# Score tiles in threes instead of twos in an exact second pass, and four lead-ins reordered

### What does this kernel compute?

```python
def fq_sym(x):                       # q, k, v
    delta = max(max(abs(x)), 1e-8) / 127
    return clip(round(x / delta), -128, 127) * delta

def fq_zero(w):                      # probabilities
    delta = max(max(w), 1e-8) / 255
    return clip(round(w / delta), 0, 255) * delta

def attention(x, ctx, Wq, Wk, Wv, Wo, bo, heads):      # second layer
    q, k, v = fq_sym(x @ Wq), fq_sym(ctx @ Wk), fq_sym(ctx @ Wv)   # then split by head
    scores = einsum('bhnd,bhmd->bhnm', q, k) * dh ** -0.5
    w = fq_zero(softmax(scores))
    return merge_heads(einsum('bhnm,bhmd->bhnd', w, v)) @ Wo + bo

def block(x, ctx):                   # both layers; the first has no rounding
    x = x + attention(ln1(x), ln1(x))
    x = x + attention(ln2(x), ctx)
    return x + geglu(ln3(x))
```

### What was edited?

In the second pass a unit is three score tiles over three PSUM banks. Two units are in PSUM (before: three of two tiles), two in `exps` (three), six in `probs` (eight); a unit now runs across the border of a group, and the products of four tiles follow three units behind. Four lead-ins are reordered:

- Second pass: the shifts of the first group are moved from `shift_rows` to `q_stack` directly, the others through DRAM as before. The load of the second stack is issued in this stage instead of at the end of the first pass, and `shift_rows` lies in two slots of `probs`.
- First layer's self-attention: the ring's first slot of `k_stack` is set first and its loads wait only for that; half of its keys are loaded from ScalarE's queue.
- First layer's cross-attention: the first of three slots is cleared, loaded and selected ahead of the other two.
- Opening: the context's first two weights are loaded and split, and the context turned, ahead of the projections' own weights; the value tiles are cleared only beside their 16 columns, and earlier.

Core of the diff (renamings and unchanged bodies left out):

```diff
 class Opening:
+    def turn(self, pe):                  # the transposes of the context, out of tensor()
+    def first_part(self, act, j): ...    # casts of weight j, as split() had them
+    def second_part(self, dve, j): ...   # differences of weight j, as split() had them
+    def scalar_ahead(self, act):
+        self.first_part(act, 0)
+        self.first_part(act, 1)
+        for c in range(2):
+            act.copy(self.hi[:, c, :], self.bank[c][:, :]).then_inc(self.s["c_hi"], 1)
...
+    def vector_ahead(self, dve):         # ctxT_lo, then second_part(1)
...
 dense_phase, sync:
                 if opening:
                     opening.load_x(sp, 0)
+                    opening.load_weight(sp, 0)
+                    load_w(0)
...
+                    load_w(1)
+                    load_w(2)
                     for b in range(1, BATCH):
                         opening.load_x(sp, b)
 dense_phase, gpsimd:
                     opening.load_ctx(pool)
-                    opening.load_weight(pool, 0)
+                    set_v(pool)
+                    opening.set_values(pool)
                     opening.load_weight(pool, 1)
 self_attention:
-                wait(sp, "a_rows_set", 2)
-                for n in range(AHEAD - 2):
-                    load(n, q_stack, q, (0, 0, 1))
-                    load(n, k_stack, kk, (0, 1, 0))
+                load(0, q_stack, q, (0, 0, 1))
+                wait(sp, "a_first_set", 2)
+                load(0, k_stack, kk, (0, 1, 0), (1,))
+                load(1, q_stack, q, (0, 0, 1))
+                wait(sp, "a_rows_set", 2)
+                load(1, k_stack, kk, (0, 1, 0))
...
+                dve.memset(words(k_stack[0:64, 0, :, :]), 1.0).then_inc(s["a_first_set"], 1)
                 dve.memset(words(parts[:, :, :]), 0.0).then_inc(s["a_parts_set"], 1)
-                dve.memset(words(k_stack[0:64, :, :, :]), 1.0).then_inc(s["a_rows_set"], 1)
+                dve.memset(words(k_stack[0:64, 1:, :, :]), 1.0).then_inc(s["a_rows_set"], 1)
 exact_self_attention:
-    UNITS = 2 * TT
-    TURNS, EXPS, KEPT = 3, 3, 8
-    LAG = 5
-    NU = NQ * UNITS
+    WIDE, TURNS, EXPS, KEPT = 3, 2, 2, 6
+    LAG = 3
+    NT = NQ * TILES
+    NU = -(-NT // WIDE)
...
-                    for r in range(2):
-                        wait(sp, "a_nat_full", PER * TILES * (BATCH - 1 + r))
-                        load_stack(sp, BATCH + r)
+                    wait(sp, "a_nat_full", PER * TILES * (BATCH - 1))
+                    load_stack(sp, BATCH)
...
                     load_v(0)
+                    load_stack(sp, BATCH + 1)
                     wait(sp, "e_shift_turned", 3)
+                    for h in range(4):
+                        first = HALF_ROWS * (h % 2) + SHIFT_ROW
+                        sp.dma_start(q_stack[first:first + 3, 0, 0, h // 2, :],
+                                     shift_rows[h:h + 1, :, 0, :]).then_inc(s["e_first_shift"], 16)
                     for x in range(2):
                         sp.dma_start(shift_dram[x * BLOCK:(x + 1) * BLOCK], shift_rows[:, :, x, :]
                                      ).then_inc(s["e_shift_stored"], 16)
                     wait(sp, "e_shift_stored", 32)
-                    load_shift(sp, 0)
+                    load_shift(sp, 0, 1)
                     load_shift(sp, 1)
...
                     def unit(u):
                         if u >= TURNS:
                             wait(pe, "a_turn_free", u - TURNS + 1)
-                        for ab in range(2):
+                        for v in range(WIDE * u, WIDE * u + width(u)):
+                            n, kt, pr, ab = v // TILES, v % TILES // 4, v % 4 // 2, v % 2
...
-                            mm = pe.matmul(sT[u % TURNS][:, ab, :], k_stack[half, slot, g, pr, kt * P:(kt + 1) * P],
+                            mm = pe.matmul(sT[u % TURNS][:, v % WIDE, :], k_stack[half, slot, g, pr, kt * P:(kt + 1) * P],
                                            q_stack[half, slot, g, pr, :], start=True, stop=True)
...
-                        if LAG < u and u - LAG < NU and (u - LAG) % 2:
-                            products(u - LAG)
+                        while made < NP4 and (4 * made + 3) // WIDE <= u - LAG:
+                            products(made)
+                            made += 1
...
-                        act.activation(exps[:, u % EXPS], sT[u % TURNS][:, :, :], ACT.Exp).then_inc(s["a_turn_free"], 1)
+                        act.activation(exps[:, u % EXPS, 0:width(u)], sT[u % TURNS][:, 0:width(u), :], ACT.Exp
+                                       ).then_inc(s["a_turn_free"], 1)
...
-                        if j == 6 and 1 <= n <= NQ:
-                            scale_output(n - 1)
+                        while scaled < NQ and (u == NU or (TILES * (scaled + 1) - 1) // WIDE + LAG + 1 <= u):
+                            scale_output(scaled)
+                            scaled += 1
 cross_attention:
-                wait(sp, "x_cleared", 3)
-                load_k(0)
+                wait(sp, "x_first_cleared", 1)
+                load_k(0, (1,))                          # the other half from ScalarE's queue
...
-                dve.memset(words(k_stack[:, 1:]), 0.0).then_inc(s["x_cleared"], 1)
                 dve.memset(words(parts[:, :, :]), 0.0).then_inc(s["x_parts_set"], 1)
-                wait(dve, "x_cleared", 3)
+                wait(dve, "x_first_cleared", 1)
+                select(slice(0, 1), "x_first_selected")
+                dve.memset(words(k_stack[:, 1:]), 0.0).then_inc(s["x_cleared"], 1)
+                wait(dve, "x_cleared", 2)
+                select(slice(1, KEYS), "x_selected")
```

More of the change, by code:

```diff
@@ L388, in store_keys, with set_values @@
             sp.dma_start(K21[m * P:m * P + M, :], self.k1[0:M, m, :]).then_inc(s["c_stored"], 16)
[L390 to L394, removed]
+    def set_values(self, pool):
+        s = self.s
+        pool.memset(self.vpad[:, :, :, DH:VCOL], 0.0).then_inc(s["c_vset"], 1)
         self.wait(pool, "c_vset", 1)
@@ L407, in store_values @@
         pool.dma_start(V21.rearrange("(t p) c -> p t c", p=P), self.v1[:, :, :]).then_inc(s["c_v_stored"], 16)
-    def tensor(self, pe):
+    def turn(self, pe):
         s = self.s
@@ L415, in tensor @@
             mm.then_inc(s["c_turned"], 1)
+    def tensor(self, pe):
+        s = self.s
         self.wait(pe, "c_lo", 2)
@@ L435, in tensor, with first_part, second_part, scalar @@
                 i += 1
[L437 to L445, removed]
+    def first_part(self, act, j):
+        w, st = self.weights[j], self.stage[j]
+        self.wait(act, f"c_w_loaded{j}", 16 * self.n_loads[j])
+        act.copy(w.tail[0:64, :], st[0:64, w.full, :])
+        act.copy(self.tail_hi[64:128, j, :], st[64:128, w.full, :])
+        act.copy(w.hi[:, :, :], st[:, 0:w.full, :]).then_inc(self.s["c_w_hi"], 1)
+    def second_part(self, dve, j):
+        w, st = self.weights[j], self.stage[j]
+        self.wait(dve, "c_w_hi", j + 1)
+        dve.tensor_tensor(w.tail[64:128, :], st[64:128, w.full, :], self.tail_hi[64:128, j, :].bitcast(F32), ALU.subtract)
+        dve.tensor_tensor(w.lo[:, :, :], st[:, 0:w.full, :], w.hi[:, :, :].bitcast(F32), ALU.subtract
+                          ).then_inc(self.s["c_w_lo"], 1)
+    def scalar_ahead(self, act):
+        self.first_part(act, 0)
+        self.first_part(act, 1)
         for c in range(2):
             self.wait(act, "c_turned", c + 1)
-            act.copy(self.hi[:, c, :], self.bank[c][:, :]).then_inc(s["c_hi"], 1)
-        split(0)
-        split(1)
+            act.copy(self.hi[:, c, :], self.bank[c][:, :]).then_inc(self.s["c_hi"], 1)
+    def scalar(self, act, split):
+        s = self.s
         for m, M in enumerate(FEAT_TILES):
@@ L454, in scalar @@
             act.copy(self.k_hi[0:M, m, :], self.bank_of(m)[0:M, :]).then_inc(s["c_khi"], 1)
+        split(0)
+        self.first_part(act, 2)
+        self.first_part(act, 3)
+        split(1)
         split(2)
-        split(3)
         for m, M in enumerate(FEAT_TILES):
@@ L462, in scalar @@
             act.copy(self.v1[:, t, :], self.bank_of(10 + t)[:, 0:D]).then_inc(s["c_out1"], 1)
[L464 to L473, removed]
+    def vector_ahead(self, dve):
         for c in range(2):
@@ L477, in vector @@
             dve.tensor_tensor(self.lo[:, c, :], self.bank[c][:, :], self.hi[:, c, :].bitcast(F32), ALU.subtract
-                              ).then_inc(s["c_lo"], 1)
-        split(0)
-        split(1)
+                              ).then_inc(self.s["c_lo"], 1)
+        self.second_part(dve, 1)
+    def vector(self, dve, split):
+        s, k = self.s, self.k
         dve.memset(k.ctx_amax[:, :, :], 0.0).then_inc(s["c_absmax"], 1)
@@ L490, in vector @@
                             ).then_inc(s["c_out"], 1)
+        split(0)
+        self.second_part(dve, 2)
+        self.second_part(dve, 3)
+        split(1)
         split(2)
-        split(3)
         self.wait(dve, "c_absmax", 1)
```

(135 more changed lines are left out.)

69 lines of the change are left out of this document (37 added, 32 removed).

### What does the profiler show before the change?

How to read it: one execution, slowest core, us unless ns; L and a number is a source line. 1 busy time by engine, 2 the same in 40 slices (tenths; PEclk the granted TensorE clock), 3 DMA queues, 4 the chain that set the end, 5 groups by cost and what they waited for, 6 DMA issues and landing times. The chain is left out here.

```text
span 3355.7 us, 47954 instructions
## 1 busy us (share of the span) xinstructions
PE 2935.8 (87%) x15594; PEld 1773.6 (53%) x15594; DVE 2164.7 (65%) x3832; ACT 1893.5 (56%) x3213; POOL 812.0 (24%) x1151
## 2 busy tenths in 40 slices
PE   6979999978696999998958999879978577899999
PEld 4754444447454888886841111111116332788888
DVE  5668888837353444444749999968868685444443
ACT  3428888845353232233549999989975355233322
POOL 3022112114651000000027888200003371200000
PEclk9979999989698999998975555555559898899999
DMA  8653333336662000001567566355723213010000
GB/s 215 211 168 102 103 107 105 93 66 162 163 178 48 20 10 19 9 0 32 150 162 176 123 145 134 65 84 83 97 56 95 76 45 93 28 35 18 25 17 16
DMA packets 358039, 296.57 MB, mean 88 GB/s; under 512 B 175590, under 2 KB 281646, under 8 KB 357854
## 3 DMA queue, kind: packets, MB, share of 16 engines
q1 hardware_dynamic: 348350, 273.92, 33.8%
q0 software_dynamic: 7392, 18.39, 2.2%
q10 hardware_dynamic: 2112, 1.97, 0.3%
HBM read 177.54 MB, written 114.52 MB: 87 GB/s over the span
## 5 line engine op out<-in xcount | busy, mean ns | idle before, releaser
L1548 PE MATMUL nat<-k_stack,q_stack 48*128 48x512 bf16 x640 | 380.7, 605 | 71.9 <-DMA k_stack<-k1w 30.2
L1347 DVE TENSOR_REDUCE neg_max<-nat 128x1 f32<-128x512 f32 x640 | 400.6, 682 | 64.5 <-PE nat L1210 64.4
L1582 DVE TENSOR_REDUCE m_all<-nat 128x1 f32<-128x512 f32 x640 | 423.9, 691 | 17.6 <-PE nat L1548 17.3
L787 POOL TENSOR_TENSOR rstd<-var_eps,neghalf 128x4 f32<-128x4 f32 x48 | 51.9, 1082 | 1579.5 <-DVE var_eps L998 1579.5
L1602 ACT ACTIVATE nat<-nat,m_all 128x512 f32<-128x512 f32 x640 | 428.4, 2096 | 2.4 <-DVE m_all L1582 2.4
L1602 ACT ACTIVATION_READ_ACCUMULATOR nat<-nat,m_all 128x1 f32 x640 | 403.1, 1639 | 0.0
L1019 DVE SCALAR_TENSOR_TENSOR ff<-outp,bias,gel 128x512 f32<-128x512 f32 x160 | 120.1, 751 | 417.3 <-PE outp L326 417.3
L1283 ACT ACTIVATE probs<-sT 128x1024 f32<-128x1024 f32 x320 | 328.2, 1027 | 91.7 <-PE sT L1219 83.5
L938 ACT ACTIVATE gel<-outp,bias 128x512 f32<-128x512 f32 x160 | 110.2, 689 | 351.6 <-PE outp L326 351.6
L1786 ACT ACTIVATE exps<-sT 128x1024 f32<-128x1024 f32 x320 | 293.4, 1567 | 9.2 <-PE sT L1735 9.2
L942 ACT CAST ff_hi<-ff 128x512 fp32r<-128x512 f32 x160 | 99.3, 620 | 311.8 <-DVE ff L1019 311.8
(11 more groups left out here) (561 smaller groups left out, 7177.7 us busy)
## 6 DMA issues: line engine op xcount, KB each, us to landing
v<-vpad SPq DMA_DIRECT2D x64, 320.0 KB, 2.8
q_stack<-q_part SPq DMA_DIRECT2D x90, 160.0 KB, 5.7
k_stack<-k1w SPq DMA_DIRECT2D x90, 160.0 KB, 10.7
q_stack<-q_hi SPq DMA_DIRECT2D x160, 64.0 KB, 2.5
k_stack<-k_hi SPq DMA_DIRECT2D x160, 64.0 KB, 2.2
v_stack<-v SPq DMA_DIRECT2D x40, 256.0 KB, 3.2
q_stack<-q_hi SPq DMA_DIRECT2D x80, 128.0 KB, 2.7
raw<-v SPq DMA_DIRECT2D x16, 640.0 KB, 15.9
```

The lines of the kernel that those rows point to most:

```text
L1347: dve.tensor_reduce(neg_max[:, n % 2, qt, 2 * pr + ab:2 * pr + ab + 1], nat[(16 * (n + 2) + t) % 3][:, :], AX.X, ALU.max, negate=True).the ...
L1548: pe.matmul(bank[i % NAT][:, :], q_stack[half, slot, g, pr, qt * P:(qt + 1) * P], k_stack[half, slot, g, pr, :], start=True, stop=True).th ...
L1582: dve.tensor_reduce(k.m_all[:, column(i // TILES, i % TILES)], bank[i % NAT][:, :], AX.X, ALU.max, negate=True).then_inc(s["e_max_ready"], 1)
```

### How fast was the old version?

| | |
|---|---|
| median of three runs | 3357.67 us (3355.22 to 3359.03) |
| the profiled execution | 3357.45 us, its span 3355.7 us |
| TensorE (PE) busy | 2935.8 us, 87% |
| VectorE (DVE) busy | 2164.7 us, 65% |
| ScalarE (ACT) busy | 1893.5 us, 56% |
| second pass, from the first to the last exponential | 2204.19 us to 2497.62 us |

### Faster or slower?

About level: a run takes 0.23% less time than it did.

The changed kernel takes 3348.05 us (median of 9 runs, 3344.32 to 3353.7); the kernel before, run beside it, 3357.29 us. The ratio is 0.9977, 95% interval 0.9968 to 0.9987: faster by 8 to 9 us, where 26 were forecast. The profiled execution took 3353.7 us (span 3352.0), 3.7 us less than that of before.

The account below looks back on a forecast made before the run. ScalarE's exponentials were taken to pace the second pass, TensorE a close second. 9.5 (units of three) + 4.5 + 4 + 2 + 6 (lead-ins) = 26 us off 3357.7 gave about 3331 us, 3312 to 3350 in eight of ten.

Parts of the forecast that it names:

- 9.5 us won: Second pass: units of three tiles give 214 ScalarE exponentials at 1.33 us, 284 us in all, 9.5 us less.
- The step that failed: Second pass: TensorE becomes the close second, needing 1.2 us of each 1.33 us period, so a little may be eaten.
- ScalarE's own period: Second pass: an exponential's period grows from 0.92 by 0.41 to 1.33 us, so 214 units take 284 us.
- The lead-ins: Four reordered phase starts: 4.5, 4, 2 and 6 us won, 16.5 us in all.
- Opening: First weight product, at 30.80 us behind other weights' splits, could start near 22; 6 us should be kept.
- First layer's self-attention: Layer 0: first keys load after a fifth of the 4.33 us memset, winning 4 us.
- Cross-attention: Its loads come before the 2.19 us memset, winning 2 us.
- Second pass: Its lead-in: first row of shifts skips DRAM, against 10.86 us of idle TensorE, winning about 4.5 us.
- The way to slower: Second pass: two banks of three leave no slack, period 1.50 us, 214 units 321 us, ending at 3369 us; slower 0.07.

### Why was the prediction wrong?

**The main cause.** The units of three made the second pass slower, not faster. Twelve of its score tiles take 5.60 us instead of 5.50; from first to last score the pass takes 297.9 us instead of 291.6. The prediction had put 9.5 us won on this, and 6.3 were lost. So the 9 us that the change wins are the lead-ins' gain less this loss. With the units of two put back beside the new lead-ins the kernel took 3342.7 us, 5 less than the changed one; with the units of three alone on the old kernel it took 3358.45 us, 1.0011 times the kernel before (interval 1.0002 to 1.0021).

**The step that failed** is that TensorE would be a close second with 1.2 us of work in a period of 1.33, of which only "a little" might be eaten. Both sizes in it were too small, and it compared the engines one by one where a ring of waits sets the period.
- Three score tiles were put at 0.85 us and the products of four at 0.45. Up to the next weight load they take 0.96 and 0.55. Tiles run side by side in pairs, and such a turn streams in 0.43 us (six tiles back to back at the start of the pass: 1.46; three alone: 1.03), so a unit alone streams in 0.85. About 0.1 us is added at each change between scores in half the rows and products in a quarter of the columns. The Trainium skill, TensorEngine Tiling (Array Packing), Key Properties, says that a change of tiling mode drains TensorE; the extra 0.1 us at each change agrees with it.
- With those numbers TensorE needs at most three steps of 1.51 (a unit and its products) and one unit of 0.85, 5.38 us for 12 tiles. By an estimate it is about 4.95 where two units follow each other without a wait, since the odd tiles of both then pair up, as in the first six tiles. ScalarE alone needs four times 1.345, also 5.38. Each would have been faster than the 5.50 before. But only two units are in PSUM, so a unit can be made only when the exponential of the unit two before it is done. From one unit that had to wait to the next there lie two steps of TensorE (3.02 us), a refill up to its exponential (1.05) and that exponential until its banks are refilled (1.50): a ring of 5.57 us, and 5.60 is what the trace shows.
- Taking work from TensorE at either place shortens the ring. With most products cut to 32 columns the kernel took 3338.78 us, with the third tile of each unit cut to 32 columns 3339.39 us, both some 9 us under the changed kernel, and the 214 exponentials then took 289 and 288 us instead of 299. TensorE's granted clock was 0.50 in the pass in all of them. So ScalarE over three banks, VectorE with two units in its buffer and the clock are not the cause.
- The depth counts by itself too: units of two with two in PSUM and two in `exps` took 3358.2 us, 15.5 over three and three. I had expected no difference there. Its trace gives 0.33 us of 0.41 a group to a wait for VectorE at the shallower `exps`; the two depths were not run apart.

**ScalarE's own period** was forecast at 1.33 us from two lone instructions of different functions; it averages 1.345, so 214 units need 288 us and not 284. From 1,024 to 1,536 columns an exponential's period grew by 0.428 us, 0.836 ns a column, and back to back little more than that is paid for each: 0.917 less 1,024 times 0.836 ns leaves 0.06 us. Merging instructions that already run back to back could win at most some 6 us, not 9.5. The Trainium skill, ScalarE: Activation LUTs, What ACT_TABLE_LOAD costs, puts an activation at 0.833 ns a column whatever the function; the 0.836 of the trace agrees.

**The lead-ins** were forecast at 16.5 us in all and the two traces have 16.2, but not each where it was put.
- Opening: 6 forecast, 6.8 in the trace; the first product came forward by 11.7 us, of which 6.8 reached the next phase.
- First layer's self-attention: 4 forecast, 5.4 found (wait of 17.40 to 12.04 us).
- Cross-attention: 2 forecast, 2.8 found (wait before the first score of 13.21 to 10.39 us).
- Second pass: 4.5 forecast, 1.2 found (last score of the first pass to first score of the second: 26.3 to 25.1 us). This term failed as well. The detour through DRAM was taken away, but the transfers of the second stack, now issued just ahead, took its place: the first score starts 9.7 us after the first of the shifts' four 3 KB transfers was issued. With units of two and the stack's load moved back this fell to 5.1 us, the way from the last score of the first pass to the first of the second to 22.4 us, and the time from 3342.7 to 3338.15 us (the intervals overlap). So the direct way is worth 4.0 of the 4.5 us once the bulk is not ahead of it.

Together, 16.2 won and 6.3 lost make 9.9 us; the medians differ by 9.2. The 16.2 come from one trace of each kernel. By the times the new lead-ins are worth some 13 us (3342.7 with units of two, 3356.02 for the kernel before beside it), and a second trace with the old lead-ins, that of the units of three alone, started the first layer's scores at 215.69 instead of 218.08 us, so the opening's 6.8 is uncertain by some 2 us.

**What was right:** the direction, and the range (3312 to 3350), which held the time by 2 us. That the lead-ins' sum came out near 16.5 in the traces is luck: three of them were put 3.0 us too low together and the fourth 3.3 us too high. The way to slower that the prediction named, no slack with two banks of three, is what happened, with 1.40 us instead of the 1.50 that it feared; VectorE's output scaling, which it counted there too, is no part of the ring that was found.

### What carries over to other kernels?

Before buffers are made wider and fewer, add up the ring and not only the engines: release, refill, other work of the refilling engine in between, and use. Two engines that need at most 5.38 us each took 5.60 with two buffers between them. Where tiles run side by side in pairs, a buffer of an odd number leaves one without a partner wherever the next buffer cannot follow at once, 0.85 us for three instead of 0.64 for one and a half pairs. And a small transfer that a stage waits for should not be issued right behind a bulk load: here the shorter way then won 1.2 us, and 4.0 with the bulk out of its way.

### What was not expected of the hardware?

The profiled execution of the changed kernel won less (3.7 us) than its median, and the traces do not tie this to the change. In the first layer's cross-attention, which the change only enters in another way, TensorE's granted clock had risen and fell again. Windows of the changed kernel, then of the kernel with units of two and the same lead-ins (busy us of PE, PEld, DVE, ACT, POOL; granted clock; DMA share; GB/s):

```profile
905.00:930.00 25.00, 24.49 (x98) 13.77 (x100) 8.43 (x17) 9.05 (x14) 11.99 (x31) 0.59 0.46 118
```

```profile
905.00:930.00 25.00, 24.65 (x146) 13.89 (x147) 12.22 (x26) 12.80 (x20) 15.82 (x42) 0.93 0.60 155
```

The same stretch got 98 matmuls instead of 146, at a clock of 0.59 (most of it at 1.2 GHz) instead of 0.93. The score matmuls of that phase took 159.4 us from first to last, against 150.9 before the change, 151.2 with units of two, and 151.5 to 153.4 in four more kernels with the same lead-ins. In the 25 us ahead of this stretch TensorE was busy for 23.12 us in the one and 22.91 in the other, at a granted clock of 0.82 in both; why it fell again in one of them stays open. A phase of one profile can thus differ by 8 us, nearly as much as the whole change is worth, and the sum of the phases has to be checked against medians.
